# Strassen products for the up projections, the residual kept in DRAM, and another order of the slots in a head

**Trace summary.** How to read it: one execution, slowest core, us unless ns; L and a number is a source line. 1 busy time by engine, 2 the same in 40 slices (tenths; PEclk the granted TensorE clock), 3 DMA queues, 4 the chain that set the end, 5 groups by cost and what they waited for, 6 DMA issues and landing times.

```text
span 2654.0 us, 37203 instructions; the slowest of 8 cores (2643.0 to 2654.0 us)
## 1 busy us (share of the span) xinstructions
PE 2414.2 (91%) x13714; PEld 1265.8 (48%) x13956; DVE 818.6 (31%) x1990; ACT 595.9 (22%) x955; POOL 268.3 (10%) x415
## 2 busy tenths in 40 slices
PE   4366999999999999979689999999999999999999
PEld 1124565565666666644234444444444444444444
DVE  2426444454444445444721112011120111201112
ACT  2013444444544545431210000000000000000000
POOL 1100100001010001026500000000000000000000
PEclk8568999999999999989899999999999999999999
DMA  9962615334161533392334426344263442634445
GB/s 214 162 140 74 107 26 87 64 57 84 30 104 19 94 65 60 61 194 68 57 64 80 80 48 111 64 80 80 48 111 64 80 80 48 111 64 80 80 90 132
DMA packets 58639, 223.04 MB, mean 84 GB/s; under 512 B 7264, under 2 KB 7776, under 8 KB 47200
## 3 DMA queue, kind: packets, MB, share of 16 engines
q0 software_dynamic: 49680, 184.77, 40.9%
q1 hardware_dynamic: 8784, 35.88, 3.9%
HBM read 396.98 MB, written 8.39 MB: 153 GB/s over the span
## 4 chain that ended last, share of the span: by engine, by line
PE 76%; DVE 11%; DMA 6%; issue 5%; ACT 1%; DVEq 1%; POOL 0%; SPq 0%; ACTq 0%; POOLq 0%
PE pb L812 33%; PE pb L829 17%; PE pb L598 8%; PE pb L605 7%; DMA ARENA<-wmod 4%; PE pb L773 2%; DMA ARENA<-xw 2%; PE pb L665 2%; PE pb L700 2%; PE pb L730 2%; PE pb L663 2%; DVE ARENA L1137 1%; DVE ARENA L1139 1%; DVE ARENA L1231 1%; DVE ARENA L1005 1%
## 5 line engine op out<-in xcount | busy, mean ns | idle before, releaser
L812 PE MATMUL pb<-ARENA 128*128 128x512 bf16 x4014 | 885.2, 380 | 32.1 <-DVE ARENA L1274 16.2
L812 PEld LDWEIGHTS pb<-ARENA 128*128 128x128 bf16 x4096 | 401.6, 98 | 515.0 <-issue 34.8
L829 PE MATMUL pb<-ARENA 128*128 128x512 bf16 x2007 | 440.5, 379 | 2.2
L605 PE MATMUL pb<-ARENA 128*128 128x512 bf16 x1482 | 369.8, 387 | 13.7 <-DVE ARENA L1013 10.3
L1274 DVE TENSOR_TENSOR ARENA<-ARENA,pb 128x512 bf16<-128x512 bf16 x128 | 88.0, 688 | 788.3 <-ACT ARENA L978 788.3
L978 ACT ACTIVATE ARENA<-pb 128x512 bf16<-128x512 f32 x128 | 76.5, 598 | 1128.2 <-PE pb L812 1128.2
L829 PEld LDWEIGHTS pb<-ARENA 128*128 128x128 bf16 x2048 | 200.4, 98 | 241.6
L913 ACT ACTIVATE ARENA<-pb 128x512 bf16<-128x512 f32 x352 | 209.5, 597 | 327.0 <-PE pb L665 223.0
L598 PE MATMUL pb<-ARENA 128*128 128x256 bf16 x2048 | 247.1, 273 | 0.0
L605 PEld LDWEIGHTS pb<-ARENA 128*128 128x128 bf16 x1536 | 148.0, 99 | 170.0 <-issue 24.2
L598 PEld LDWEIGHTS pb<-ARENA 128*128 128x128 bf16 x2048 | 197.5, 98 | 39.3
(11 more groups left out here) (117 smaller groups left out, 1619.5 us busy)
## 6 DMA issues: line engine op xcount, KB each, us to landing
ARENA<-wu POOLq DMA_DIRECT2D x64, 1024.0 KB, 8.4
ARENA<-wmod POOLq DMA_DIRECT2D x128, 256.0 KB, 13.1
ARENA<-wl POOLq DMA_DIRECT2D x64, 512.0 KB, 6.6
ARENA<-wmod POOLq DMA_DIRECT2D x32, 512.0 KB, 22.4
ARENA<-xw SPq DMA_DIRECT2D x16, 1024.0 KB, 15.8
ARENA<-wk POOLq DMA_DIRECT2D x16, 512.0 KB, 19.4
ARENA<-wq POOLq DMA_DIRECT2D x16, 512.0 KB, 6.2
ARENA<-wv POOLq DMA_DIRECT2D x8, 1024.0 KB, 10.4
```

Of the source, the lines that this page charges most:

```text
L605: mm = e.matmul(pjb(wi)[:], wqk_sb[:, (2 * h + (kind == "Q")) % 3, dc, :], hT[:, dc, w * 512:(w + 1) * 512], start=(dc == 0), stop=(dc == 15))
L812: mm = e.matmul(bank[:], wu_sb[:, hc % 4, pr, dc, :], h2[:, dc, hf * 512:(hf + 1) * 512], start=(dc == 0), stop=(dc == 15))
L829: mm = e.matmul(pb[4 + i % 4][:], wl_sb[:, l % 4, hl, :], act[:, hl, hf * 512:(hf + 1) * 512], start=(hl == 0), stop=(hl == 15))
```

**Starting point.**

| | before |
|---|---|
| time, median of 3 runs (lowest to highest) | 2654.59 us (2652.98 to 2657.17) |
| the profiled execution: own time / span | 2655.6 / 2654.0 us |
| TensorE busy in matmuls | 2414.2 us (91%) |
| VectorE / ScalarE / GpSimd busy | 818.6 (31%) / 595.9 (22%) / 268.3 us (10%) |
| chain that ended last, by engine | TensorE 76%, VectorE 11%, DMA 6% |
| mean granted TensorE clock, all cores | 0.962 to 0.964 |
| granted clock, 1505 to 1968 us (up and down) | 1.00 |

**Reference program.**

```python
mod = (silu(c) @ wmod).reshape(4, 6, 1, -1)
sa, ca, ga, sb, cb, gb = (mod[:, k] for k in range(6))
ga, gb = clamp(ga), clamp(gb)            # sign kept, |g| >= 0.25
h = layernorm(x) * (1 + ca) + sa
x = x + ga * attention(h)                # 16 heads: compressed, selected and window branches, gated, then Wo
h = layernorm(x) * (1 + cb) + sb
ff_gate = h @ w_gating[0]                # 2048 -> 8192 ("up")
ff1     = h @ w_gating[1]                # 2048 -> 8192 ("up")
x = x + gb * ((gelu(ff_gate) * ff1) @ w_linear)   # 8192 -> 2048 ("down")
```

**Patch.** Four of the 64 hidden chunks are computed as before. The other 60 go in 30 pairs. For each pair and each of the two matrices (gate, value), the product of a 2x2 block matrix of weights (two chunks by two halves of the features) and a 2x2 block matrix of activations (two halves of the features by two halves of the tokens) is formed from seven products of 8 matmuls each instead of eight (Winograd's form). VectorE makes four sums of activations once (`tq`), four sums of weight blocks per matrix (`sums`), and adds the products up with seven additions per matrix (`combine`). The sums take the place of `x2`: the residual is stored to the output in DRAM after the output projection, and each down result is scaled into a two-deep `stage` and added there by a DMA that accumulates (`acc_store`). In the head stages the M slot moves to the third place and OT behind the window slots; the slot `_w_slot(h, 6)` gets three shares of projection matmuls; the mean of the keys is taken in four parts; and one small addition per merge goes, its value being put in through a row of T and vcx. Around the start of the feed-forward, the first up product waits for h2 slice by slice, and two of VectorE's gating multiplications stand between slices of the second norm.

```diff
-        q = [_w_slot(h, 0), _w_slot(h, 2),
+        q = [_w_slot(h, 0), _w_slot(h, 2), Slot("M", h),
              _s_slot(h, [(0, 0, 4, 0)]), _s_slot(h, [(8, 0, 4, 0)])]
+        q += [_s_slot(h, [(1, 1, 3, 0), (3, 3, 1, 384)]), _s_slot(h, [(9, 1, 3, 0), (11, 3, 1, 384)]),
+              _s_slot(h, [(2, 2, 2, 0), (10, 2, 2, 256)]),
+              _w_slot(h, 4), _w_slot(h, 6)]
         if h > 0:
             q.append(Slot("OT", h - 1))
...
+            share = [3 if s.kind == "W" and s.js[0] == 6 else 1 for s in el]
...
+    def acc_store(l):   # GpSimd
+        e.wait_ge(S["dn_ev"], 2 * l + 2)
+        e.dma_start(out=outT[dc * 128:(dc + 1) * 128, :], in_=stage[:, l % 2, :], accum_op=ALU.add
+                    ).then_inc(S[f"acc_{l % 2}"], 16)
...
+            elif hc >= 8:  # weights of a pair are reloaded when the pair two before is done
+                e.wait_ge(S["fp"], 14 * ((hc - 8) // 2 + 1))
...
     def up(u):   # TensorE; now only u < 8
+                    if u == 0 and pr == 0:
+                        e.wait_ge(S["h2_a"], dc + 1)
...
+        def fast(v):   # TensorE
...
+            product(v, "p1", lambda k: w(a, k), lambda k: h2[:, k, 0:512])
+            e.wait_ge(S["s_rdy"], v + 1)
+            product(v, "p6", lambda k: sm(2, k), lambda k: tm(2, k))
+            product(v, "p7", lambda k: sm(3, k), lambda k: tm(3, k))
+            product(v, "p5", lambda k: sm(1, k), lambda k: tm(1, k))
+            product(v, "p2", lambda k: w(a, 8 + k), lambda k: h2[:, 8 + k, 0:512])
+            product(v, "p4", lambda k: w(b, 8 + k), lambda k: tm(4, k))
+            product(v, "p3", lambda k: sm(4, k), lambda k: h2[:, 8 + k, 512:1024])
...
-        e.wait_ge(S["h2_a"], 16)
...
     def merge(h, j, se):   # VectorE
-            ci(e.tensor_tensor(dn, den, afx[:, 3 * j:3 * j + 3], ALU.add))
-            cw(e)
-            ci(e.reciprocal(rc, dn))
+            ci(e.reciprocal(rc, den))
...
         for dc in range(16):
             norm2(1, dc)
+            if dc in (3, 11):
+                gated(dc // 8)
...
+        def fast_v(v):   # VectorE; sums: 128x1024 bf16, combine: 128x512 f32 from PSUM, times: 128x512 to bf16
...
+            combine(v, "u2", "p6", pc, u2s)
+            if not last:
+                sums(v + 1, 1)
+            combine(v, "u3", "p7", u2s, u3s)
+            if not last:
+                sums(v + 1, 2)
+            combine(v, "c22", "p5", u3s, cts[:, 0, :])
+            if pr:
+                times(v, "c22", hb, 1)
+            combine(v, "u4", "p5", u2s, u2s)
+            if not last:
+                sums(v + 1, 3)
+            combine(v, "c11", "p2", pc, cts[:, 1, :])
+            if pr:
+                times(v, "c11", ha, 0)
+            combine(v, "c21", "p4", u3s, cts[:, 2, :])
+            if pr:
+                times(v, "c21", hb, 0)
+            if not last:
+                sums(v + 1, 4)
+            combine(v, "c12", "p3", u2s, cts[:, 3, :])
+            if pr:
+                times(v, "c12", ha, 1)
...
         def dn_out(i):
-            t = x2[:, dc, hf * 512:(hf + 1) * 512]
-            e.scalar_tensor_tensor(t, pb[4 + i % 4][:], modv[:, 80 + dc:81 + dc], t, ALU.mult, ALU.add
-                                   ).then_inc(S["dn_ev"], 1)
+            if hf == 0 and l >= 2:
+                e.wait_ge(S[f"acc_{l % 2}"], 16 * (l // 2))
+            e.tensor_scalar(stage[:, l % 2, hf * 512:(hf + 1) * 512], pb[place_down(i) % 8][:], modv[:, 80 + dc:81 + dc],
+                            None, ALU.mult).then_inc(S["dn_ev"], 1)
```

More of the change, by code:

```diff
@@ L19 @@
 EPS = 1e-5
+FLOOR = 1e-30
 NP_RING = 5
@@ L67, in _consts_for_parity @@
     c["tri"] = (tk <= tq).astype(np.float32).astype(BF)
-    af = np.zeros((128, 8, 3), np.float32)
-    af[:, :, 2] = (own < 63).astype(np.float32).reshape(8, 128).T
-    c["afx"] = af.reshape(128, 24)
     return c
@@ L218, in _plan @@
                 el = el[:[s.kind for s in el].index("C") - 1]
+            share = [3 if s.kind == "W" and s.js[0] == 6 else 1 for s in el]
             for k, s in enumerate(el):
-                s.f0 = (units * k // len(el)) // 2 * 2
-                s.f1 = (units * (k + 1) // len(el)) // 2 * 2 if k + 1 < len(el) else units
+                s.f0 = units * sum(share[:k]) // sum(share) // 2 * 2
+                s.f1 = units * sum(share[:k + 1]) // sum(share) // 2 * 2
                 s.done = [STAGE_WINS[h][u // 32] for u in range(s.f0, s.f1) if u % 32 == 31]
@@ L236, with fv_at, fp_at, pairs_of @@
 NWO = 32
-UNITS = [(hc, 0) for hc in range(4)] + [(hc, 1) for hc in range(4)] + \
-        [(hc, hf) for hc in range(4, 64) for hf in range(2)]
-UIDX = {u: i for i, u in enumerate(UNITS)}
+UNITS = [(hc, 0) for hc in range(4)] + [(hc, 1) for hc in range(4)]
+NPAIR = 30
+FV = ({"u2": 1, "u3": 2, "c22": 3, "u4": 4, "c11": 5, "c21": 6, "c12": 7},
+      {"u2": 1, "u3": 2, "c22": 3, "x22": 4, "u4": 5, "c11": 6, "x11": 7, "c21": 8, "x21": 9, "c12": 10,
+       "x12": 11})
+TILE = {"c22": 0, "c11": 1, "c21": 2, "c12": 3}
+PROD = {"p1": 1, "p6": 2, "p7": 3, "p5": 4, "p2": 5, "p4": 6, "p3": 7}
+def fv_at(v, name):
+    return 18 * (v // 2) + 7 * (v % 2) + FV[v % 2][name]
+def fp_at(v, name):
+    return 7 * v + PROD[name]
+def pairs_of(g):
+    return range(0, 6) if g == 0 else range(6 + 8 * (g - 1), 6 + 8 * g)
+def pair_hc(p):
+    return 2 * p + 4
+BANKS_FREED = []
+for _g in range(4):
+    for _p in pairs_of(_g):
+        for _v in (2 * _p, 2 * _p + 1):
+            BANKS_FREED += [("p1c", _v + 1)] + [("fv", fv_at(_v, _n)) for _n in ("u2", "u3", "u4", "c11", "c21", "c12")]
+    BANKS_FREED += [("dn_ev", _i + 1) for _i in range(32 * _g, 32 * _g + 32)]
+def place(v, name):
+    return 7 * v + PROD[name] - 1 + 32 * (pair_hc(v // 2) // 16)
+def place_down(i):
+    g = i // 32
+    return 14 * (pairs_of(g)[-1] + 1) + i
 MOD_ORDER = [4, 0, 5, 1, 6, 2, 7, 3]
@@ L270, in build_nc @@
     tri_c = din("tri", (128, 128), BF16)
-    afx_c = din("afx", (128, 24))
     outT = nc.dram_tensor("outT", [D, OT], F32, kind="ExternalOutput").ap()
@@ L284, in build_nc @@
                "wo_ps", "x2_rdy", "sq2", "acc2u", "accb", "st2_ps", "var2", "rstd2", "h2_a", "h2_n", "h2_b", "acc1u",
-               "up_ps", "gel", "act_rdy", "dn_ps", "dn_ev", "out_st", "chv", "cha"):
+               "up_ps", "gel", "act_rdy", "dn_ps", "dn_ev", "st_x", "s_rdy", "t_rdy", "fp", "fv", "p1c", "ge", "acc_0", "acc_1", "chv", "cha"):
         sem(nm)
@@ L317, in build_nc @@
     banda = sbt("banda_sb", [128, 158], BF16)
-    afx = sbt("afx_sb", [128, 24], F32)
     modv = sbt("modv", [128, 96], F32)
@@ L350, in build_nc @@
     wl_sb = view(64, [128, 4, 16, 128], BF16)
-    gel_sb = view(80, [128, 2, 512], BF16)
+    gel_sb = view(80, [128, 8, 512], BF16)
+    stage = view(88, [128, 2, OT], F32)
+    tsum = view(96, [128, 4, 8, 512], BF16)
+    ssum = view(128, [128, 2, 4, 8, 128], BF16)
+    p1s = view(144, [128, 2, 512], F32)
+    u2s = view(148, [128, 512], F32)
+    u3s = view(150, [128, 512], F32)
+    cts = view(152, [128, 4, 512], F32)
     cos_sb = view(96, [128, NT], BF16)
@@ L412, in build_nc @@
     first_c = [(cT_sb[:], cT), (ones[:], ones_c), (identf[:], identf_c)]
-    late_c = [(ident[:], ident_c), (tri[:], tri_c), (banda[:], banda_c), (afx[:], afx_c),
+    late_c = [(ident[:], ident_c), (tri[:], tri_c), (banda[:], banda_c),
               (cos_sb, cos_c), (sin_sb, sin_c), (eexp, eexp_c), (cmpadd, cmpadd_c), (impadd, impadd_c),
@@ L447, in sync_prog @@
             e.dma_start(out=x2[:, dc, :], in_=xo_d[dc]).then_inc(S[f"xo_{dc}"], 16)
[L448 to L451, removed]
+        for i in range(NWO):
+            hf, dc = i // 16, i % 16
+            e.wait_ge(S["x2_rdy"], i + 1)
+            e.dma_start(out=outT[dc * 128:(dc + 1) * 128, hf * 512:(hf + 1) * 512],
+                        in_=x2[:, dc, hf * 512:(hf + 1) * 512]).then_inc(S["st_x"], 16)
+        e.wait_ge(S["st_x"], 16 * NWO)
+        for k in range(2):
+            e.wait_ge(S[f"acc_{k}"], 512)
     def pool_prog(e):
@@ L491, in mod_load @@
                             ).then_inc(S[f"wm_{i % 8}"], 16)
+        mod_load(0)
         for h in range(16):
@@ L495, in pool_prog @@
                 kq_load(2 * h + 3)
+                mod_load(h + 1)
             if h % 2 == 0 and h < 14:
                 v_load(h // 2 + 1)
-            mod_load(h)
             if h < 14:
@@ L533, in u_load @@
         def u_load(hc):
-            if hc >= 4:
-                if UIDX[(hc - 4, 1)] + 1 > 0:
-                    e.wait_ge(S["up_ps"], UIDX[(hc - 4, 1)] + 1)
+            if hc >= 8:
+                e.wait_ge(S["fp"], 14 * ((hc - 8) // 2 + 1))
+            elif hc >= 4:
+                e.wait_ge(S["up_ps"], hc + 1)
             else:
@@ L553, in pool_prog @@
         gather_out(1)
+        def acc_store(l):
+            if l == 0:
+                e.wait_ge(S["st_x"], 16 * NWO)
+            e.wait_ge(S["dn_ev"], 2 * l + 2)
+            dc = l % 16
```

(223 more changed lines are left out.)

3 lines of the change are left out of this document (removed).

**Estimate beforehand.** TensorE was taken to set the feed-forward's pace, with VectorE having to keep up. The sum was 2654.6 - 104 - 20 - 20 + 12 + 4 = 2527 us; the forecast was 2528 us, range 2495 to 2590 us.

**Outcome.** Run time went down by 5.9%.

| | before | after |
|---|---|---|
| time, median of 3 runs | 2654.59 us | 2497.14 us |
| ratio, 95% interval | | 0.9405 [0.9378, 0.9433] |
| profiled execution: own time / span | 2655.6 / 2654.0 us | 2496.92 / 2495.4 us |
| TensorE busy in matmuls | 2414.2 us (91%) | 2319.1 us (93%) |
| VectorE / ScalarE / GpSimd busy | 818.6 / 595.9 / 268.3 us | 1235.6 / 633.9 / 324.6 us |

The kernel got 157.5 us (5.9%) faster; the sum had said 127.6. In some executions the cores of a die ran at a lower granted clock (2708.35 us was one of the three of the changed kernel, beside 2496.92 and 2497.14); the ratios and the times of the experiments leave these out.

What follows compares the result with a forecast made beforehand.

Steps and rivals of the forecast that it cites:

- main cause: Feed-forward up projections: Strassen takes 480 of the pairs' 3840 matmuls, at 0.216 us each, so 104 us go.
- the late VectorE: Value matrix of each pair: six VectorE operations between p5 and p4 delay the last weight sum, 0.4 us x 30 = +12 us.
- The step that M's 16 matmuls (the modulation's part of a head) fill the waits for the merge: Head stages: M's matmuls and a shorter merge take half of TensorE's 42.4 us of bank waits, -20 us.
- The step that the start of the feed-forward gives back 20 us: Feed-forward start: gating between norm slices and per-slice waits return some 20 us of the 16.2 and 11.6 us VectorE waits.
- The accumulating store: End of the kernel: the last accumulation ends later than a plain store, +4 us.
- the strongest way to slower: Accumulating DMA must land in under 9 us; at 13, each of 64 rows loses 2 us, end near 2680 us.

**Why the prediction was right, and where it was wrong.**

The kernel went from 2654.6 to 2497.1 us; the forecast was 2528 us, from a sum of 2527, in a range of 2495 to 2590. Direction and main cause were right. Two steps were wrong in their mechanism and one in its size; the measured time lies 30 us below the sum. The heads gave 27 us more than the sum said and the late VectorE, 12 us, did not come; the start of the feed-forward gave 11 us less. The errors partly cancelled, and the time lies only 2 us above the lower end of the range, so that it fell inside is partly luck.

**The main cause: 480 matmuls fewer in the up projections.** The sum took 480 x 0.216 = 104 us. From the 257th up matmul to the last down matmul the time fell from 1270.0 to 1169.2 us, by 100.8. This stretch has 5408 matmuls instead of 5888, the seven-product ones ran at 0.216 us each as the up matmuls had before, with 3.1 us of waits in all, and the granted clock was 1.00 in both kernels. With the head stages of before put back, so that the new feed-forward stood alone, the kernel took 2541.2 us, 0.9582 of before: the feed-forward side, its start and the store included, is worth 111 us.

**The step that VectorE comes late with the last weight sum of each value matrix, +12 us, failed.** TensorE waited 1.1 us for it in all. The step priced every operation at its recorded length, with an estimated 0.1 us more for each wait on its own results, and set six of them against the 3.5 us from p5 to p4. But the last sum is due only when p1 of the next matrix ends, after four products of 8 matmuls (6.9 us), and VectorE operations that do not wait start 0.60 us apart, while each is recorded with 0.68 to 0.69. So the nine operations from the addition behind p5 to the end of the last sum took 6.30 us; by their recorded lengths and the three recorded waits of 0.17 us they would take 6.69, and by that estimate the sum would come about 0.3 us late. By the Trainium skill (Vector Engine (DVE) Microarchitecture Reference, Measured stream behaviour on trn2) a built-in one- or two-source operation costs 1.0417 ns per column and about 75 ns per instruction after queue overlap: an estimate of 0.61 us for 512 f32 columns, and the trace agrees with 0.60. The worry was nearly right all the same: two more sums per value matrix, 1.59 us, made the kernel 36.5 us slower, with 26 waits of 1.4 us. VectorE is busy for half of the whole span, but at this point its margin is about 0.1 us.

**The step that M's 16 matmuls (the modulation's part of a head) fill the waits for the merge, -20 us, failed in mechanism and was too small.** The heads gave 47.4 us, and TensorE's waits for banks that the merge frees fell from 42.4 to 3.6. A bank is wanted again four blocks of queries later; for the second half of the blocks that is in the middle of the same head, where the longest waits lay (1.5 to 2.0 us), and not in the next head. With the place of the transposes (OT) and the shares alone put back, the waits were 29.7 us and the kernel took 2523.2 us, though M stood third; with M and its loads back in their old places as well, they were 28.0. With only OT put back they were 5.5, and the kernel took 2502.9 us. So the three shares of projection matmuls in the slot before the middle of the head take most of the waits away: they give VectorE, which also has the rotation and key mean of the projected windows to do there, time to finish the first two of four merges before the products that release the other two. Whether OT's new place would do some of this with one share was not run. The shorter merge and the split key mean are worth roughly 8 us. M and its loads matter in another way: back in their old places, with the rest new, M waited 19.3 us for its own weights on the slowest core (4.3 on the best) and the kernel took 2523.6 us. Whether M's place or the order of its loads spares that was not separated.

**The step that the start of the feed-forward gives back 20 us was mis-sized: 8.8.** The first 256 up matmuls took 89.1 us before and 80.3 after. The waits of 11.6 and 16.2 us became six of 17.6 together (3.7 for the residual and 3.4 for the norm's slices, 8.6 and 1.9 for the gating). VectorE still has the rest of the norm to do, and the gating multiplications stand behind its slices; the wait was cut up more than removed. TensorE's mean granted clock in this stretch, with its waits, was 0.83 before and 0.89 after, against 1.00 on both sides of it.

**The accumulating store, +4 us at the end, held: +4.6.** The 4 us were not worked out from a row. The store was also the strongest way to slower, with a limit of about 9 us for its landing, beyond which each row was to cost TensorE time. It lands in 9.5 us, and VectorE waited 188 us for it, but TensorE waited 0.0 us in the down products, which ran at 0.216 us each. Their results go round all eight banks, and VectorE took the latest one 8.0 us after its last matmul, where the bank is wanted again after seven more products, 24 us. The DMA engines have less left: in the first of the four down groups they were busy for 92% of the time, in that of the kernel before for 54%.

Two small gains were not in the sum: 4.7 us before the heads and 1.5 in the output projection. Their cause is open; the heads began at 268 to 271 us in all runs of the new feed-forward, whatever their own order.

**What to carry to other kernels.**

Trading matmuls for vector work pays as long as the vector engine meets each deadline, so read the margin at the operation that releases TensorE, not from the mean load: here it was 0.1 us at a load of half. When TensorE waits for a bank, follow the vector engine back to what it was busy with, and put independent matmuls ahead of the products that release its next work, not only ahead of the ones that wait. A wait on the second engine costs nothing while the buffers between it and the first hold: here a delay of 8 us against 24.

**What the runs showed of the hardware.**

- VectorE operations without a wait between them overlap by about 0.09 us in the records (0.60 us from start to start at 0.69 us long), for 512 f32 columns from PSUM as for 1024 bf16 columns from SBUF. The Trainium skill (VectorE: DVE Perf Modes, The DRAIN you can't avoid) has the next operation start only when the pipe is empty, and earlier where it isn't held; the second is what this trace shows.
- An accumulating DMA of 512 KB from SBUF into f32 rows in DRAM landed in 9.5 us (median) beside weight loads, while the median landing of the 512 KB weight loads of the down products went from 6.6 to 12.0 us. Neither made TensorE wait.
